# One wait for five chunks and five scatters in a row, in the expert phase of a language-model tower

## The chip, the cores and the metric

The kernel runs on one core of one Trainium2 chip. The metric is the device time of one execution in microseconds (us); the time of a kernel is the median of its runs. Lower is better.

## The reference, cut to what matters

The input is 128 sequences of 128 token numbers, 16384 tokens in all. They go through an embedding, four encoder layers, a gated linear attention block, and a routed feed-forward block with 16 experts. Only the last one is touched by the change:

```python
N = B * S                                   # 16384 tokens of width 128
logits = xf @ switch_w.T + switch_b
probs = jax.nn.softmax(logits, axis=-1)
route_probs = jnp.max(probs, axis=-1)
routes = jnp.argmax(probs, axis=-1)         # one of E = 16 experts
...
capacity = int(CAPACITY_FACTOR * N / E)
keep = pos < capacity
buf = jnp.zeros((E, capacity, D), dtype=xf.dtype).at[routes, pos].set(xf)
y = jnp.einsum('ecd,efd->ecf', buf, expert_w) + expert_b[:, None, :]
gathered = y[routes, jnp.minimum(pos, capacity - 1)]
out = jnp.where(keep[:, None], gathered, xf) * route_probs[:, None]
return out.reshape(B, S, D)
```

Here xf is the layer norm of the tower's output h, and the result is h + out.

## The kernel before, in words

Most of the time goes to the tower: 16 rounds of two streams of 512 tokens each pass through all layers, with an order of work on each engine that is written out by hand (TURNS). At the end of a round the kernel writes a plain result for every token to `out`, and GpSimd scatters one row of 132 numbers for each kept token (the token's values, mean, scale, gate and token number) into a table in DRAM, `slot_rows`, at a place that belongs to the token's expert (L1363, four indirect DMAs for each stream).

The last phase goes through the table by expert: 16 experts of 1280 places, each cut into CHUNKS = 10 chunks of 128 places. Every engine runs a loop over 8 pairs of experts (`Fori(0, E // 2)`) with 20 chunks in its body. There are two buffers, b = 0 for the first expert of a pair and b = 1 for the second: `xin[b]` (the rows; the trace names buffer 0 w1s, whose space it uses), `idp[b]` (ten columns of token numbers) and `yo[b]` (ten finished chunks; the trace names them hid). For each chunk:

- SyncE loads an expert's 660 KB of rows, ahead of time (L404, L409).
- VectorE writes the token numbers of ten chunks at the head of an expert (L1276, after waits for the load and for f_free), then normalises the rows chunk by chunk (L1286).
- TensorE transposes the chunk (L649), ScalarE copies the transpose (L861), TensorE multiplies it with the expert's weights (L655) and adds the bias as a second product (L657).
- VectorE finishes the chunk: product times gate plus the row itself, into `yo[b]` (L1292). This raises f_o by one.
- GpSimd scatters the 128 finished rows to their tokens' places in `out` (L1389), one indirect DMA for each chunk. Places without a token carry an index out of bounds and are skipped.

What sets the order around the scatters are semaphores. f_o starts at 4 and counts finished chunks; TensorE waits for it as well, since a result bank comes free when its chunk is finished. Each scatter adds 16 to f_out[b] when it has landed. SyncE waits for the ten scatters of an expert (L410; L411 in the trace) and then raises f_free[b], for which VectorE waits before it overwrites idp[b] and yo[b] for the next expert in that buffer. SyncE's own order in a pair is: wait for the finished chunks of b, load the next rows into xin[b], wait for the ten landings, raise f_free[b], and the same for the other buffer. After the loop it waits for all landings (L413), and the kernel ends.

A wait on GpSimd goes through the helper `wait_alone` (L345), which adds an increment of a semaphore that nothing waits for:

Of the kernel before, what the change touches and what calls it, by code (L numbers as in the profile page):

```python
# [40 lines left out]
E = 16  # L41
ROW = D + 4
CHUNKS = 10
SLOTS = CHUNKS * P
FAR = 1.0e6
DECAY_MAX = 960.0
# [54 lines left out]
def build(nc, tok, emb, pos, wq, wk, wv, wo, w1, w2, vec, gq, gk, gv, gg, gk1_t, gk2, gb, go, go_t, sw, sb, ew, eb, out):  # L101
# [5 lines left out]
    CAP = int(1.2 * N / E)  # L107
    assert CAP <= SLOTS and E * SLOTS < FAR and N < FAR

    with ExitStack() as ctx:  # L110
        def sbuf(name, shape, dt=F32):
            return ctx.enter_context(nc.sbuf_tensor(name, shape, dt))

        def sem(name):
            return ctx.enter_context(nc.semaphore(name))

        slots_dram = nc.dram_tensor("slot_rows", (E * SLOTS, ROW), F32, kind="Internal").ap()

# [139 lines left out]
        def each(name):  # L258
# [44 lines left out]
        f_o = sem("f_o")  # L303
# [19 lines left out]

        xin = [w1s[:].rearrange("p l f -> p (l f)")[:, 0:CHUNKS * ROW].rearrange("p (c r) -> p c r", r=ROW),
               sbuf("xin1", [P, CHUNKS, ROW])[:]]
        xfn = [eq[0], ek[0], qf[0], kf[0]]
        idp = [sbuf("idp0", [P, CHUNKS], U32), sbuf("idp1", [P, CHUNKS], U32)]
        yo = [hid[b][:].rearrange("p j (a d) -> p (j a) d", d=D)[:, 0:CHUNKS, :] for b in range(2)]

# [10 lines left out]
        def slot_rows(e):  # L340
            return slots_dram[bass.ds(e * SLOTS, SLOTS), :].rearrange("(p c) r -> p c r", p=P)

        alone = {e: sem(f"alone_{e}") for e in ("pool", "dve")}

        def wait_alone(eng, s, value):  # L345

            eng.wait_ge(s, value)
            eng.sem_inc(alone["pool" if eng.engine == nc.gpsimd.engine else "dve"], 1)
# [3 lines left out]
        def _(sp):  # L352
# [8 lines left out]
            with nc.allow_non_contiguous_dma("small operands, once"):  # L361
# [14 lines left out]
                sp.wait_ge(const2, 1)  # L376
                for c in range(E * CHUNKS // 10):
                    sp.dma_start(slots_dram[c * SLOTS:(c + 1) * SLOTS, :].rearrange("(p c) r -> p c r", p=P),
                                 void_row[:].unsqueeze(1).to_broadcast([P, CHUNKS, ROW])).then_inc(void_out, 16)
# [485 lines left out]
        def _(dve):  # L865
# [339 lines left out]
            def slots(it, s):  # L1205
# [8 lines left out]
                if s == STREAMS - 1:  # L1214
# [4 lines left out]
                yield  # L1219
                dve.tensor_scalar(slot_f[s][:], m2[s][:], -float(SLOTS), float(E * SLOTS - 1), ALU.mult, ALU.add) \  # L1220
                    .then_inc(r_slot[s], 1)
# [83 lines left out]
        def _(pool):  # L1305
# [53 lines left out]
            def scatter(it, s):  # L1359
                pool.wait_ge(r_slot[s], it * 7 + 7)  # L1360
                wait_alone(pool, r_dve[s], it * R_DVE + 19)
                for q in range(SEQS):
                    pool.indirect_dma_start(slots_dram, bass.IndirectOffsetOnAxis(ap=slot[s][:, q:q + 1], axis=0),  # L1363
                                            row[s][:, q, :], None, bounds_check=E * SLOTS - 1, oob_is_err=False) \
                        .then_inc(row_out[s], 16)
# [19 lines left out]
            with pool.Fori(0, E // 2) as e2:  # L1385
                for b in range(2):
                    for c in range(CHUNKS):
                        wait_alone(pool, f_o, e2 * (2 * CHUNKS) + b * CHUNKS + c + 5)
                        pool.indirect_dma_start(out, bass.IndirectOffsetOnAxis(ap=idp[b][:, c:c + 1], axis=0),  # L1389
                                                yo[b][:, c, :], None, bounds_check=N - 1, oob_is_err=False) \  # L1390
                            .then_inc(f_out[b], 16)
# [44 lines left out]
```

## Time and profile before

| | |
|---|---|
| time, median of 3 runs | 3142.18 us (3140.16 to 3142.84) |
| profiled execution, span from first to last instruction | 3138.2 us (its own time is not listed beside it) |
| instructions | 34088 |
| TensorE busy, over the span | 2791.8 us (89%) |
| VectorE busy | 1800.8 us (57%) |
| ScalarE busy | 1603.0 us (51%) |
| GpSimd busy | 433.2 us (14%) |
| scatters of the last phase (L1389) | 160, busy 157.2 us, 982 ns each |

A span counts from the first to the last instruction of the core; the time of a run has a little around it. Shares of busy time are over the whole span, and the last phase takes the last 270 us or so of it. In a timeline, the number in brackets is how long the engine sat idle before an instruction, and what the profile names as having ended that; "issue" is time for which it shows no event. SPq and POOLq are the sequencers of SyncE and GpSimd.

### The profile page before, as it was taken

To read this page: it belongs to the slowest core of one execution; us is meant where nothing else is said; L and a number is where in the kernel's file an instruction comes from. 1 tells how busy PE (TensorE), PEld (TensorE's weight loads), DVE (VectorE), ACT (ScalarE), POOL (GpSimd) and SP (SyncE) were. 2 spreads that over 40 slices of the span, in tenths; PEclk is the share of its full clock that TensorE was granted. 3 is DMA by queue.
4 is the path that set the end of the run, shared out by engine and by line. 5 is a ranking of instruction groups with operands and counts; after the bars stand their busy time and mean duration, and the time that the engine had idled before them with its cause. 6 is when DMAs were issued, how large, how long until landed. Compare 5 with 4: busy or idle time off the path is not lost.

```text
span 3138.2 us, 34088 instructions
## 1 busy us (share of the span) xinstructions
PE 2791.8 (89%) x10096; PEld 1645.3 (52%) x10096; DVE 1800.8 (57%) x4146; ACT 1603.0 (51%) x2793; POOL 433.2 (14%) x456
## 2 busy tenths in 40 slices
PE   4899899898999898998989898998989898986998
PEld 3455555555555555555555554555555554544666
DVE  4566565656566565656565655656565656643443
ACT  2465555565555555555655555555556555551111
POOL 1010010202020100102020201002020202013555
PEclk9999999999999999999999999999999999995555
DMA  9100000100000000000000000000010101001111
GB/s 178 31 13 5 3 18 0 21 0 17 3 14 4 10 6 1 16 0 16 0 13 3 13 4 8 8 0 15 0 16 0 12 3 12 4 6 49 60 57 28
DMA packets 60769, 52.47 MB, mean 17 GB/s; under 512 B 12620, under 2 KB 53389, under 8 KB 60545
## 3 DMA queue, kind: packets, MB, share of 16 engines
q1 hardware_dynamic: 47106, 34.81, 4.8%
q0 software_dynamic: 13568, 16.80, 3.8%
q14 instruction: 84, 0.69, 0.1%
q8 instruction: 11, 0.18, 0.0%
HBM read 24.51 MB, written 38.34 MB: 20 GB/s over the span
## 4 chain that ended last, share of the span: by engine, by line
PE 70%; DVE 12%; ACT 11%; issue 6%; SPq 1%; POOL 0%; DMA 0%; DVEq 0%; POOLq 0%; ACTq 0%
PE bank L457 25%; PE bank L531 11%; PE bank L503 7%; PE bank L545 4%; PE bank L498 4%; PE bank L572 4%; PE bank L657 3%; PE bank L564 3%; ACT sq L724 3%; PE bank L487 2%; PE bank L655 2%; ACT rs L732 2%; ACT rs L729 2%; DVE n L1035 2%; PE bank L649 2%
## 5 line engine op out<-in xcount | busy, mean ns | idle before, releaser
L531 PE MATMUL bank<-hid,w2s 128*128 128x512 f32 x1024 | 485.7, 593 | 0.0
L1363 POOL DMA_INDIRECT slot_rows<-row,slot x128 | 130.1, 1016 | 2471.7 <-DVE slot L1230 2435.9
L710 ACT ACTIVATE hid<-bank,zb 128x512 f32<-128x512 f32 x512 | 336.7, 683 | 123.0 <-PE bank L457 121.0
L503 PE MATMUL bank<-sq,mean_all 128*128 128x512 f32 x576 | 317.9, 634 | 87.3 <-ACT sq L724 86.7
L531 PEld LDWEIGHTS bank<-hid,w2s 128*128 128x128 f32 x1024 | 191.9, 189 | 157.0 <-issue 121.6
L457 PE MATMUL bank<-n_hi,up_hi 128*128 128x512 f32 x512 | 239.6, 468 | 38.8 <-DVE n_hi L1040 36.7
L729 ACT ACTIVATE rs<-bank,eps_tower 128x512 f32<-128x512 f32 x256 | 175.7, 686 | 174.7 <-PE bank L503 172.6
L1035 DVE SCALAR_TENSOR_TENSOR n<-bank,zmix,rs 128x512 f32<-128x512 f32 x128 | 95.7, 748 | 254.3 <-ACT rs L732 251.9
L693 ACT ACTIVATE ek<-bank,zcol 128x512 f32<-128x512 f32 x128 | 88.0, 687 | 280.5 <-PE bank L457 280.5
L457 PE MATMUL bank<-n_hi,up_lo 128*128 128x512 f32 x512 | 218.2, 426 | 0.0
L503 PEld LDWEIGHTS bank<-sq,mean_all 128*128 128x128 f32 x576 | 92.6, 190 | 238.0 <-ACT sq L724 228.6
L457 PE MATMUL bank<-n_lo,up_hi 128*128 128x512 f32 x512 | 213.3, 417 | 0.0
L701 ACT ACTIVATE t<-t,eps_attn 128x512 f32<-128x512 f32 x128 | 92.3, 721 | 231.6 <-DVE t L1021 231.6
L1035 DVE SCALAR_TENSOR_TENSOR x<-bank,zdown,rs 128x512 f32<-128x512 f32 x128 | 95.7, 748 | 192.8 <-ACT rs L732 192.7
L732 ACT ACTIVATE rs<-rs 128x512 f32<-128x512 f32 x288 | 180.9, 628 | 7.8
L1389 POOL DMA_INDIRECT out_rows<-hid,idp x160 | 157.2, 982 | 113.8 <-issue 81.7
L498 PE MATMUL bank<-cx,wos 128*128 128x512 f32 x256 | 139.1, 625 | 31.7 <-DVE cx L1030 31.7
L724 ACT ACTIVATE sq<-bank,zdown 128x512 f32<-128x512 f32 x128 | 87.7, 685 | 152.1 <-PE bank L531 152.1
L998 DVE TENSOR_SCALAR ek<-ek 128x512 f32<-128x512 f32 x128 | 54.7, 427 | 185.2 <-ACT ek L693 185.2
L724 ACT ACTIVATE sq<-bank,zmix 128x512 f32<-128x512 f32 x128 | 88.0, 687 | 133.9 <-PE bank L498 133.9
L1344 POOL DMA_INDIRECT rows<-in_emb,idx x136 | 140.5, 1033 | 114.1 <-issue 114.1
L457 PEld LDWEIGHTS bank<-n_hi,up_hi 128*128 128x128 f32 x512 | 101.8, 199 | 95.9 <-DVE n_hi L1040 68.5
(289 smaller groups left out, 5770.9 us busy)
## 6 DMA issues: line engine op xcount, KB each, us to landing
slot_rows<-void_row SPq DMA_DIRECT2D x16, 660.0 KB, 14.1
out_rows<-plain SPq DMA_DIRECT2D x32, 256.0 KB, 2.3
w1s<-slot_rows SPq DMA_DIRECT2D x8, 660.0 KB, 4.0
xin<-slot_rows SPq DMA_DIRECT2D x8, 660.0 KB, 4.0
out_rows<-hid,idp POOLq DMA_INDIRECT x160
rows<-in_emb,idx POOLq DMA_INDIRECT x136, 3.9
slot_rows<-row,slot POOLq DMA_INDIRECT x128, 2.2
w1s<-in_w SPq DMA_DIRECT2D x1, 1024.0 KB, 9.0
```

The lines of the kernel that those rows point to most:

```text
L457: return pe.matmul(out_[:], split_w[w][k][:, l, c], moving[:], start=start, stop=stop)
L498: pe.matmul(banks[s][0][:], wos[:, l, :], cx[s][:], start=False, stop=True).then_inc(s_z[s], 1)
L503: pe.matmul(banks[s][b][:], mean_all[:], sq[s][:], start=True, stop=True).then_inc(s_var[s], 1)
L531: mm = pe.matmul(banks[s][3][:], w2s[:, l, j, :], hid[s][:, j, :], start=False, stop=j == FB - 1)
L710: act.activation(hid[s][:, j, :], banks[s][b][:], ACT.Relu, bias=zb1[:, l, j:j + 1]) \
L724: act.activation(sq[s][:], banks[s][b][:], ACT.Square, bias=shift).then_inc(s_sq[s], 1)
L729: act.activation(rs[s][:], banks[s][b][:], ACT.Ln, bias=eps[:]).then_inc(s_rs[s], 1)
L732: act.activation(rs[s][:], rs[s][:], ACT.Exp, scale=-0.5).then_inc(s_rs[s], 1)
L1035: dve.scalar_tensor_tensor(out=dst, in0=banks[s][b][:], scalar=shift, in1=rs[s][:], op0=ALU.add, op1=ALU.mult).then_inc(s_y[s], 1)
L1344: pool.indirect_dma_start(rows[s][:, q, :], None, emb, bass.IndirectOffsetOnAxis(ap=idx[s][:, q:q + 1], axis=0), bounds_check=VOCAB - 1, o ...
L1363: pool.indirect_dma_start(slots_dram, bass.IndirectOffsetOnAxis(ap=slot[s][:, q:q + 1], axis=0), row[s][:, q, :], None, bounds_check=E * S ...
L1389: pool.indirect_dma_start(out, bass.IndirectOffsetOnAxis(ap=idp[b][:, c:c + 1], axis=0), yo[b][:, c, :], None, bounds_check=N - 1, oob_is_ ...
```

## The change

In the scatter loop GpSimd waits at every fifth chunk alone, and for the fifth chunk from there: before, the scatter of chunk c waits until chunk c is finished; now the first of five (c = 0 and c = 5) waits until chunk c + 4 is finished, and the four behind it have no wait. The increments that go with the waits that are left out go too. The scatters, what they move and the semaphores that they raise stay as they are.

```diff
@@ -41,6 +41,7 @@
 CHUNKS = 10
+GROUP = 5
 SLOTS = CHUNKS * P
@@ -1385,7 +1386,8 @@
             with pool.Fori(0, E // 2) as e2:
                 for b in range(2):
                     for c in range(CHUNKS):
-                        wait_alone(pool, f_o, e2 * (2 * CHUNKS) + b * CHUNKS + c + 5)
+                        if c % GROUP == 0:
+                            wait_alone(pool, f_o, e2 * (2 * CHUNKS) + b * CHUNKS + c + GROUP + 4)
                         pool.indirect_dma_start(out, bass.IndirectOffsetOnAxis(ap=idp[b][:, c:c + 1], axis=0),
                                                 yo[b][:, c, :], None, bounds_check=N - 1, oob_is_err=False) \
                             .then_inc(f_out[b], 16)
```

GpSimd's instructions at the end of the loop's body before, the last three scatters of the second expert (each scatter waits for f_o; the register instruction works out the value of the next wait):

```order
L1389 DMA out_rows<-hid1,idp1 16384x128 [waits f_o]
L347 REGISTER_ALU
L1389 DMA out_rows<-hid1,idp1 16384x128 [waits f_o]
L347 REGISTER_ALU
L1389 DMA out_rows<-hid1,idp1 16384x128 [waits f_o]
L1385 REGISTER_ALU
L1385 COMPARE_AND_BRANCH
```

The same place with the change, the two groups of the second expert:

```order
L1391 DMA out_rows<-hid1,idp1 16384x128 [waits f_o]
L1391 DMA out_rows<-hid1,idp1 16384x128 x4
L348 REGISTER_ALU
L1391 DMA out_rows<-hid1,idp1 16384x128 [waits f_o]
L1391 DMA out_rows<-hid1,idp1 16384x128 x4
L1386 REGISTER_ALU
L1386 COMPARE_AND_BRANCH
```

Four of five scatters have lost their wait and the register instruction ahead of it; no instruction moves on another engine.

## Rows read from the trace of the kernel before

**Rows 1.** The page: the span, and the granted TensorE clock in 40 slices.

```profile
span 3138.2 us, 34088 instructions
...
PEclk9999999999999999999999999999999999995555
```

**Rows 2.** Busy time by stretches: length; PE, PEld, DVE, ACT, POOL busy; granted clock, DMA share, GB/s.

```profile
2903.00:2936.00 33.00, 31.71 (x101) 22.30 (x101) 13.90 (x42) 5.58 (x21) 19.68 (x21) 0.50 0.23 68
3002.00:3035.00 33.00, 31.73 (x101) 22.32 (x102) 13.88 (x42) 5.54 (x21) 19.72 (x21) 0.50 0.17 48
```

**Rows 3.** The chain that ended last, in order of time: start us, us, what.

```profile
2870.03 0.79 PE bank L655 x2
...
2901.58 0.17 DVE idp L1276
...
2902.06 0.49 PE bank L649
...
2902.99 0.79 PE bank L655 x2
...
2904.50 0.40 PE bank L649
...
2906.05 0.41 PE bank L649
...
3100.67 0.79 PE bank L655 x2
```

**Rows 4.** GpSimd's timeline inside a pair: start, us, engine, line, operation, idle before.

```profile
2908.87 0.98 POOL L1389 DMA_INDIRECT out_rows<-hid,idp  x1 [0.57 <-issue]
2910.42 0.98 POOL L1389 DMA_INDIRECT out_rows<-hid,idp  x1 [0.57 <-issue]
```

**Rows 5.** The last rows of the timeline, and SyncE's waits there (us, times, longest).

```profile
3131.63 0.35 DVE L1292 SCALAR_TENSOR_TENSOR hid<-bank,xin 128x128 f32<-128x128 f32 x1 [1.10 <-PE bank L657]
3132.85 0.98 POOL L1389 DMA_INDIRECT out_rows<-hid,idp  x1 [0.47 <-issue]
...
SPq L413 <- DMA out_rows<-hid,idp: 31.3, 1, 31.3
SPq L110 <- PEq L110: 2.9, 1, 2.9
```

**Rows 6.** GpSimd's timeline where it had fallen behind.

```profile
2963.10 0.98 POOL L1389 DMA_INDIRECT out_rows<-hid,idp  x1 [1.66 <-DVE hid L1292]
...
2968.25 1.00 POOL L1389 DMA_INDIRECT out_rows<-hid,idp  x1 [0.30 <-issue]
...
3060.47 0.98 POOL L1389 DMA_INDIRECT out_rows<-hid,idp  x1 [3.24 <-DVE hid L1292]
```

**Rows 7.** The last four scatters of the phase before, and line L1363's landings.

```profile
2857.96 1.02 POOL L1363 DMA_INDIRECT slot_rows<-row,slot  x1 [31.75 <-DVE slot L1230]
2859.28 0.98 POOL L1363 DMA_INDIRECT slot_rows<-row,slot  x1 [0.30 <-issue]
...
2861.86 0.98 POOL L1363 DMA_INDIRECT slot_rows<-row,slot  x1 [0.30 <-issue]
...
DMA to landing us min/median/max: 2.1/2.2/4.7
```

**Rows 8.** Timeline from a pair's last scatter on, and SyncE's wait for its landing.

```profile
2901.55 0.33 SPq L409 DMA_DIRECT2D xin<-slot_rows  x1
...
2902.21 0.98 POOL L1389 DMA_INDIRECT out_rows<-hid,idp  x1 [0.47 <-issue]
...
SPq L411 <- DMA out_rows<-hid,idp: 3.5, 1, 3.5
...
2914.13 0.38 DVE L1276 CAST idp<-xin 128x10 uint32<-128x10 f32 x1
```

**Rows 9.** VectorE's first normalisation of a pair, in two boundaries (timeline).

```profile
2934.61 0.34 DVE L1286 TENSOR_SCALAR eq<-w1s 128x128 f32<-128x128 f32 x1
...
2967.54 0.45 DVE L1286 TENSOR_SCALAR eq<-w1s 128x128 f32<-128x128 f32 x1
```

## The prediction

> **What bounds the kernel now.** I read the page first: a span of 3138.2 us, and a granted TensorE clock that stands at nine tenths nearly to the end and at five tenths in the last slices [rows 1]. Those last slices are the expert phase, the only place that the change touches. A table by stretches of 33 us, one pair of experts each, shows TensorE busy for 31.7 of 33 us at a granted clock of 0.50 (its lower level, 1.2 GHz), and GpSimd for 19.7 [rows 2]. So GpSimd has room, and TensorE has none.
>
> The chain of waits in order of time says the same [rows 3]. Within a pair it is TensorE alone: from one transpose (L649) to the next is 2906.05 - 2904.50 = 1.55 us. Between two pairs it passes through VectorE and ScalarE: the row numbers (L1276) at 2901.58, the first transpose at 2902.06, the first product (L655) at 2902.99. The first product of the first pair starts at 2870.03 and that of the last at 3100.67, so a pair takes (3100.67 - 2870.03) / 7 = 32.95 us. The scatters (L1389) are not in this chain until the last pair, where it follows them for lack of anything later.
>
> GpSimd's own timeline gives its part: a scatter is busy 0.98 us, then GpSimd sits idle 0.57 until the next chunk, so scatters start 1.55 us apart, at TensorE's pace [rows 4]. The "issue" that the row names as releaser is this pacing: the scatter waits for a chunk that VectorE has just finished.
>
> At the very end there is nothing left to hide a scatter [rows 5]. VectorE finishes the last chunk at 3131.63 + 0.35 = 3131.98. The last scatter starts 0.87 later, at 3132.85. SyncE's wait for the landing (L413, 31.3 us long) ends just after 3135.0, and 2.9 us of closing wait bring the span to 3138.2. The last 6.2 us of the kernel are one scatter and what follows it.
>
> **The change, part by part.**
>
> *Removed.* Per pair, 16 of 20 waits for f_o and 16 of 20 increments of a semaphore that nobody reads, 128 of each in all. What can they be worth? If a scatter could start sooner for it, the 0.57 us before each would shrink, but that gap is the wait for the chunk, which stays with TensorE. Where GpSimd had fallen behind and its waits were already met, it started five scatters with wait and increment from 2963.10 to 2968.25, 5.15 / 4 = 1.29 us apart with an idle gap of 0.30 [rows 6]. Scatters of the earlier phase (L1363), which have no wait between them, start 3.90 / 3 = 1.30 us apart with the same 0.30 [rows 7]. With and without wait and increment the spacing is the same, so they are hidden behind the scatter's own 1.29. I take the removal at 0.
>
> *Added: later starts.* The first scatter of a group now waits for the fifth chunk. It starts when the fifth scatter of the group starts before, and the other four follow 1.29 us apart. So each group ends 4 x 1.29 = 5.15 us later than now. Groups come 5 x 1.55 = 7.75 us apart and a group occupies 4 x 1.29 + 0.98 = 6.13, so one is through before the next is due, with 1.6 us to spare.
>
> *Who waits for that, inside the phase.* The landing of ten scatters frees a buffer pair (yo, idp): SyncE waits for it (L410, L411), increments f_free, and VectorE waits for f_free before it writes the row numbers of the expert two further on. For the second expert the last scatter starts at 2902.21, and SyncE's wait, begun when its load was issued at 2901.55 + 0.33 = 2901.88, lasts 3.5 us, to 2905.4; the landing thus took 3.2 [rows 8]. The row numbers that need it are written at 2914.13. Moved by 5.15, the buffer comes free at 2910.5, still 3.6 us early. For the first expert the row numbers are due as many chunks and a boundary later, so its margin is no smaller. SyncE's next load stands behind that wait in program order, and its own wait for f_o comes later still. I take this at 0; the bound above is the fourth rival.
>
> *VectorE beside GpSimd.* At a boundary between pairs the first normalisation (L1286) is on the chain. It took 0.34 us in the boundary at 2934 and 0.45 in the one at 2967, where GpSimd was running five scatters in a row [rows 9]. That is 0.11, seven times 0.8 us, if bursts lay across every boundary. But the third group of a pair starts about 7.75 us before the fourth, at 2894.5, and is through 6.13 later, at 2900.6; the boundary's row numbers come at 2901.58 and the fourth group at 2902.21, as that scatter does now. So 0, with 0.8 as the bound above.
>
> *The end.* The last group starts at 3132.85, as the last scatter does now, and its fifth scatter 5.15 later, at 3138.00. Landing and closing wait follow as before. VectorE has nothing left to do there, as in the rows of the earlier phase, which are the nearest case. Bounds: at the busy time alone the four would take 4 x 0.98 = 3.9 us; at the steady pace of today 4 x 1.55 = 6.2. I take 5.15, the spacing seen twice. The landing of five in a row is not seen in this phase; the nearest row is that of the earlier scatters, a median of 2.2 and at most 4.7 us each while they start 1.3 apart [rows 7], so landings overlap.
>
> The Trainium skill (DMA: Bandwidth & Descriptors, section Anatomy of one DMA) puts a DMA from GpSimd at about 2.0 us fixed plus its bytes over 436 GB/s, most of it the receipt of the write. If a row of scatters paid this each time, an estimate from that page for 64 KB is 2.15 us, and four of them would add 8.6, for 3150.8 us. The page calls it completion latency, which need not be paid in series. What [rows 7] show, starts 1.3 apart against landings of 2.2, decides; the other case is the fourth rival.
>
> *Sum.* 0 + 0 + 0 + 5.15. The profiled execution would go from a span of 3138.2 to 3143.3. Its own time is not shown beside it; the median of the runs is 4.0 us above this span, which I take as what lies around it. The forecast is 3142.18 + 5.15 = **3147.3 us**, 0.16% slower. What a measurement of this kernel can tell from no change is about 0.2%, 6.3 us, so the likeliest outcome is a loss too small to be told.
>
> **The rivals.**
>
> *The scatters hold the chunks back* (faster). Place: the buffer that ten scatters free, for which VectorE's row numbers and with them all chunks wait. Both sides run at 1.55 us, so GpSimd might be the one that leads, with waiting and incrementing in its 0.57. Then 160 x (1.55 - 1.29) = 42 us go and the tail comes on top: 3142.2 - 42 + 5.2 = 3105. It decides if buffers come free after their row numbers are due; they come 8.7 us before, 2905.4 against 2914.13 [rows 8], and [rows 6] show GpSimd at 1.29 with waits and increments. Chance 0.04.
>
> *The end is covered in part* (no change that shows). If the closing 2.9 us were a fixed step that runs beside the scatters, and not behind them, up to its length would be hidden, and the rest of 5.15 is 2.2: 3144.4. Against it: that wait follows SyncE's wait for the landing [rows 5]. Chance 0.06.
>
> *A stall of GpSimd in the last group* (slower by more). Twice in the phase GpSimd paused with work at hand, 1.66 and 3.24 us instead of 0.30 [rows 6]. Today each is made up for before anyone needs the buffer. If one falls into the last five scatters it adds 1.4 to 2.9: 3148.7 to 3150.3. Pauses are two in 160 scatters, but with another stream of instructions they can move. Chance 0.08.
>
> *Landings of a row come one after another* (slower by more). At 2.2 us each [rows 7] the last would land 4 x 2.2 = 8.8 us later than now, for 3151.0, and the buffer would come free at 2902.21 + 5 x 2.2 = 2913.2, just in time. At the 3.2 us of [rows 8] it would come at 2918.2, 4.1 us late in each of seven pairs: 28, and 12.8 at the end, for 3183. The buffers decide once a landing comes 8.7 us later than today. For it: the load of 660 KB that SyncE issues just before the fourth group [rows 8]. Against it: [rows 7], starts 1.3 apart. Chance 0.04.
>
> *VectorE and GpSimd shut each other out* (slower by more). Mechanism here: each boundary's first normalisation would wait for a whole scatter, 0.98 us, seven times 6.9: 3154.2 with the tail. This needs bursts across the boundary, and [rows 9] show 0.11 for it. The Trainium skill (SBUF — State Buffer, section SBUF: two separate sides) tells of such a rule, an exclusive lock on a pair of ports that VectorE and GpSimd share, held for a whole instruction. The 0.45 us row does not bear out a whole instruction. Chance 0.02.
>
> **How the numbers follow.** The forecast keeps 0.76. Its own range runs from the bound of 3.9 us, with the 2.0 that the lowest run lies under the median, to 6.2 with the 0.7 of the highest: 3144 to 3149. The range reaches to the stalls and takes in the 0.8 of the boundaries: 3144 to 3151, which leaves out the first rival, the last two and the edges. Slower by over 0.2% means above 3148.5: a sixth of the forecast's own case (0.13), and the last three rivals (0.14), 0.27 together. Faster by over 0.2%: the first rival, 0.04. Within it: the rest, 0.69.
>
> **What would show it.** In the new profile: a pair still 32.95 us from first product to first product; GpSimd idle in gaps of 1.3 to 1.6 us before each group and 0.30 inside it; SyncE's waits for landings (L411) longer by 5 us, VectorE's row numbers not waiting; after VectorE's last operation five scatters 1.29 apart, and a span near 3143.3. The prediction is wrong if a pair changes by more than 0.1 us, if the spacing in a group is not 1.29, or if the span ends other than about 5.4 us after the last scatter's start.

## The result, and the profile after

Over 20 runs of each, the changed kernel takes 3146.0 us at the median and the kernel before 3141.57: a ratio of 1.0015, 95% interval 1.0009 to 1.0022. That is 4.7 us slower, 2.8 to 6.9; the forecast was 5.15. The loss is real, since the interval lies above 1; at 0.15% it is smaller than the 0.2% that the prediction took as what one measurement can tell. One of the 20 runs of the changed kernel took 5287.77 us at a granted clock of 1.0, against 0.925 to 0.929 in the others; it is left out of the ratio, and why it was so long is not known.

The page of the changed kernel: the span, the granted clock, and the group of the scatters (busy us, mean ns, idle before). Lines of the changed kernel stand one or two further down: its L1391 is the L1389 of the kernel before.

```profile
span 3141.9 us, 33832 instructions
...
PEclk9999999999999999999999999999999999995555
...
L1391 POOL DMA_INDIRECT out_rows<-hid,idp x160 | 158.0, 988 | 117.9 <-DVE hid L1293 75.9
```

The scatters are the same 160 of 0.98 us. The clock still stands at one half in the last phase [rows 1].

GpSimd's timeline around the fourth group of the first pair: start, us, line, operation, idle before.

```profile
2898.34 0.98 POOL L1391 DMA_INDIRECT out_rows<-hid,idp  x1 [0.30 <-issue]
2900.84 0.98 POOL L1391 DMA_INDIRECT out_rows<-hid,idp  x1 [1.52 <-DVE hid L1293]
2902.13 0.98 POOL L1391 DMA_INDIRECT out_rows<-hid,idp  x1 [0.30 <-issue]
...
2905.99 0.98 POOL L1391 DMA_INDIRECT out_rows<-hid,idp  x1 [0.30 <-issue]
2910.64 0.98 POOL L1391 DMA_INDIRECT out_rows<-hid,idp  x1 [3.65 <-DVE hid L1293]
```

In a group the gap is 0.30 us and the starts are (2905.99 - 2900.84) / 4 = 1.29 apart; before a group GpSimd now waits 1.5 to 1.6 us, and 3.65 where the boundary between pairs lies in the wait, a case that the forecast of 1.3 to 1.6 had left out. In the kernel before, the gap was 0.57 at most scatters [rows 4].

The chain that ended last: first products of the first and the last pair.

```profile
2868.66 0.79 PE bank L656 x2
...
3099.18 0.79 PE bank L656 x2
```

A pair takes (3099.18 - 2868.66) / 7 = 32.93 us, against 32.95 [rows 3]. Nothing inside the phase has moved.

The end: VectorE's and GpSimd's last rows of the timeline, then SyncE's waits in the phase (us in total, times, longest).

```profile
3130.14 0.35 DVE L1293 SCALAR_TENSOR_TENSOR hid<-bank,xin 128x128 f32<-128x128 f32 x1 [1.10 <-PE bank L658]
3131.37 0.98 POOL L1391 DMA_INDIRECT out_rows<-hid,idp  x1 [1.52 <-DVE hid L1293]
...
3136.52 0.98 POOL L1391 DMA_INDIRECT out_rows<-hid,idp  x1 [0.30 <-issue]
...
SPq L412 <- DMA out_rows<-hid,idp: 106.8, 14, 8.7
...
SPq L414 <- DMA out_rows<-hid,idp: 32.7, 1, 32.7
SPq L111 <- PEq L111: 2.9, 1, 2.9
```

VectorE is done at 3130.49. The group starts 0.88 later, its fifth scatter 3136.52 - 3131.37 = 5.15 after its first, and the span ends 5.4 after that. From VectorE's last result to the end of the span there are 3141.9 - 3130.49 = 11.41 us, where there were 3138.2 - 3131.98 = 6.22 [rows 5].

The two spans differ by 3.7 and not by 5.2, and the reason lies ahead of the phase: VectorE writes the first row numbers (the token numbers in idp, L1277 here) at 2867.25 here and at 2868.62 in the kernel before, 1.37 us apart, after code that is the same in both. Counted from those row numbers to the end of the span, the phase takes 274.65 us in place of 269.58: 5.07 more. The experiments below are read in this way as well, because it leaves out what runs differ by before the phase; each such phase is that of one profiled execution.

### The profile page after: what moved, and what is told of

Its sections match the earlier page's. It is cut to its first block, busy times and chain, and to the rows that moved or that the text cites. A ratio compares the mean times of both kernels' runs of the same rounds, so it can differ in the third digit from the quotient of the medians.

```text
span 3141.9 us, 33832 instructions
## 1 busy us (share of the span) xinstructions
PE 2790.2 (89%) x10096; PEld 1644.6 (52%) x10096; DVE 1792.4 (57%) x4146; ACT 1604.2 (51%) x2793; POOL 434.5 (14%) x456
## 4 chain that ended last, share of the span: by engine, by line
PE 71%; DVE 12%; ACT 11%; issue 5%; SPq 1%; DMA 0%; DVEq 0%; POOL 0%; POOLq 0%; ACTq 0%
PE bank L458 25%; PE bank L532 11%; PE bank L504 7%; PE bank L546 4%; PE bank L658 4%; PE bank L499 4%; PE bank L573 4%; PE bank L565 3%; ACT sq L725 3%; PE bank L656 2%; PE bank L488 2%; ACT rs L733 2%; PE bank L650 2%; ACT rs L730 2%; DVE n L1036 2%
## 5 line engine op out<-in xcount | busy, mean ns | idle before, releaser
L1391 POOL DMA_INDIRECT out_rows<-hid,idp x160 | 158.0, 988 | 117.9 <-DVE hid L1293 75.9
L999 DVE TENSOR_SCALAR ek<-ek 128x512 f32<-128x512 f32 x128 | 54.4, 425 | 184.5 <-ACT ek L694 184.5
```

## The experiments

The theory: the loss is the tail, four starts of 1.29 us after the last chunk; waits, increments and the later freeing of buffers are hidden. The rivals: something inside the pairs pays; the removed waits were worth something; the margin of the buffers is smaller or larger than said. Where an edit names `scatters(e2, group)`, it is the loop of the changed kernel with GROUP as an argument.

**Five in a row everywhere but in the last pair.**

```diff
+            with pool.Fori(0, E // 2 - 1) as e2:
+                scatters(e2, 5)
+            scatters(E // 2 - 1, 1)
```

> Five in a row in pairs 1 to 7, one wait for each scatter in the last pair. Theory (the loss is the tail alone): the time of the kernel before, within 1 us; last scatter starts 0.87 us after the end of VectorE's last operation; a pair takes 32.93 to 32.95 us. Rival (something inside the pairs pays for the bursts): 3 to 4 us slower than the kernel before, with pairs 0.4 to 0.6 us longer than 32.95.

Measured: ratio to the kernel before 1.0001 (0.9992 to 1.001). The last rows of VectorE and GpSimd in its timeline, and its span:

```profile
3129.80 0.35 DVE L1292 SCALAR_TENSOR_TENSOR hid<-bank,xin 128x128 f32<-128x128 f32 x1 [1.10 <-PE bank L657]
...
3131.02 0.98 POOL L1390 DMA_INDIRECT out_rows<-hid,idp  x1 [0.47 <-issue]
...
span 3136.4 us, 33842 instructions
```

The tail is back to 3136.4 - 3130.15 = 6.25 us, and the phase takes 269.49 us. Seven pairs in eight keep the change, and they cost nothing.

**Five in a row in the last pair alone.**

```diff
+            with pool.Fori(0, E // 2 - 1) as e2:
+                scatters(e2, 1)
+            scatters(E // 2 - 1, 5)
```

> One wait for each scatter in pairs 1 to 7, five in a row in the last pair. Theory (tail alone): the whole loss, 5.2 us against the kernel before, and in the profile five starts 1.29 us apart after VectorE's last operation. Rival (inside the pairs): under 1.5 us slower.

Measured: ratio 1.0019 (1.001 to 1.0029), phase 274.75 us. The last group in its timeline:

```profile
3129.88 0.98 POOL L1390 DMA_INDIRECT out_rows<-hid,idp  x1 [1.53 <-DVE hid L1292]
...
3135.03 0.98 POOL L1390 DMA_INDIRECT out_rows<-hid,idp  x1 [0.30 <-issue]
```

One pair in eight has the change, and the whole loss is there: 5.17 us of phase, 5.15 between these two starts. The two runs together settle where the loss lies.

**Ten in a row.** `scatters(e2, 10)` in all pairs.

> Ten in a row in every pair. Theory: the tail grows to 9 x 1.29 = 11.6 us. The second expert's buffer comes free 11.6 us later than before, some 1.9 us after its row numbers are due, but the first transpose that needs them starts 2.3 us after that, so a pair stays at 32.95 and the loss is 11.6 us in all. Rival (the margin is what the row numbers' start says): about 1.9 us in each of seven pairs on top, 25 us in all, with pairs of 34.9 us.

Measured: ratio 1.0043 (1.0029 to 1.0057), 13.5 us; phase 281.32 us, 11.74 more than before, and pairs of (3105.01 - 2874.28) / 7 = 32.96 us. VectorE's row numbers of a second expert, the normalisation behind them and the transpose that uses it, the same place in the seventh pair, and the row numbers of the first and the last pair (timeline):

```profile
2954.77 0.17 DVE L1276 CAST idp<-xin 128x10 uint32<-128x10 f32 x1 [1.96 <-SPq L411]
2954.86 0.34 DVE L1286 TENSOR_SCALAR qf<-xin 128x128 f32<-128x128 f32 x1
...
2955.46 0.47 PE L649 MATMUL bank<-ident,qf 128*128 128x128 f32 x1
...
3086.89 0.17 DVE L1276 CAST idp<-xin 128x10 uint32<-128x10 f32 x1 [2.38 <-SPq L411]
...
3087.37 0.47 PE L649 MATMUL bank<-ident,qf 128*128 128x128 f32 x1
...
2874.28 0.17 DVE L1276 CAST idp<-w1s 128x10 uint32<-128x10 f32 x1 [11.59 <-DMA w1s<-slot_rows]
...
3105.01 0.17 DVE L1276 CAST idp<-w1s 128x10 uint32<-128x10 f32 x1 [0.20 <-issue]
```

VectorE now does wait for the buffer, 1.89 to 2.38 us in every pair from the second on. TensorE does not notice 1.96: the transpose starts at its turn, 1.55 us after the one before it at 2953.91, and 0.26 us after the normalisation has ended. It notices 2.38: there the transpose comes 1.76 us after the one before it at 3085.61, and that pair takes 33.12 us, where the other six take 32.92 to 32.96. So at a second expert the cover is about 1.96 + 0.26 = 2.2 us longer than the margin at the row numbers, by the distance that VectorE runs ahead of TensorE there.

**Twenty in a row.** One wait for all chunks of a pair.

```diff
+                wait_alone(pool, f_o, e2 * (2 * CHUNKS) + 2 * CHUNKS + 4)
                 for b in range(2):
                     for c in range(CHUNKS):
-                        wait_alone(pool, f_o, e2 * (2 * CHUNKS) + b * CHUNKS + c + 5)
```

> One wait for the twenty chunks of a pair, twenty scatters in a row. Theory: tail of 19 x 1.29 = 24.5 us, and now the first expert's buffer comes free some 14.4 us after the next pair needs it (ten scatters, 11.6, and a landing of 2.2 after the last chunk), so seven pairs take about 47 us in place of 33: 125 us slower in all, about 3267. Rival (buffers still come free in time): 24.5 us slower, pairs of 32.95 us.

Measured: 3267.46 us, ratio 1.0404 (1.0385 to 1.0423); phase 395.75, 126.2 more. Row numbers in the timeline, and the wait of TensorE in the phase:

```profile
2870.35 0.17 DVE L1276 CAST idp<-w1s 128x10 uint32<-128x10 f32 x1 [11.51 <-DMA w1s<-slot_rows]
2917.87 0.17 DVE L1276 CAST idp<-w1s 128x10 uint32<-128x10 f32 x1 [14.80 <-SPq L411]
...
3202.37 0.17 DVE L1276 CAST idp<-w1s 128x10 uint32<-128x10 f32 x1 [14.65 <-SPq L411]
...
PE bank L649 <- DVE eq L1286: 124.0, 8, 15.7
```

Pairs take (3202.37 - 2870.35) / 7 = 47.43 us. This is the case in which the buffers do come free too late, and it looks as the prediction's rival would have looked: VectorE waits for SyncE's f_free, and TensorE for VectorE. Here there is hardly any cover beyond the row numbers: they begin a pair, VectorE does not run ahead there, and of a wait of 14.65 to 14.80 us TensorE pays 47.43 - 32.95 = 14.48. The tail adds 24.8 us, the buffers 7 x 14.48 = 101.4.

**Two waits and two increments at each scatter of the kernel before.**

```diff
                     for c in range(CHUNKS):
-                        wait_alone(pool, f_o, e2 * (2 * CHUNKS) + b * CHUNKS + c + 5)
+                        for _ in range(2):
+                            wait_alone(pool, f_o, e2 * (2 * CHUNKS) + b * CHUNKS + c + 5)
```

> The kernel before with two waits and two increments ahead of each scatter. Theory (waits and increments are hidden behind the scatter before): the time of the kernel before, within 1 us, scatters 1.55 us apart as before. Rival (each wait with its increment costs GpSimd some tenths of a us on the path): slower by 160 times that, 16 us for 0.1 us each.

Measured: ratio 1.0001 (0.9992 to 1.001), phase 269.87 us. Its last rows in the timeline:

```profile
3133.97 0.35 DVE L1292 SCALAR_TENSOR_TENSOR hid<-bank,xin 128x128 f32<-128x128 f32 x1 [1.10 <-PE bank L657]
...
3133.84 0.98 POOL L1390 DMA_INDIRECT out_rows<-hid,idp  x1 [0.57 <-issue]
3135.29 0.98 POOL L1390 DMA_INDIRECT out_rows<-hid,idp  x1 [0.47 <-issue]
```

From VectorE's end at 3134.32 to the last scatter it is 0.97 us, in place of 0.87 [rows 5]: a wait with its increment costs 0.1 us where nothing covers it, once. 160 of them would be 16 us, and 0.29 is what the phase shows. The other 0.2 are no waits: in one boundary the first normalisation, at 2969.76, took 0.55 us in place of 0.34, beside scatters in a row, and that pair takes 33.13 us, where the other six take 32.92 to 32.97.

**The increments put back into the changed kernel.**

```diff
                         if c % GROUP == 0:
                             wait_alone(pool, f_o, e2 * (2 * CHUNKS) + b * CHUNKS + c + GROUP + 4)
+                        else:
+                            pool.sem_inc(alone["pool"], 1)
```

> The changed kernel with the increments put back, one ahead of each scatter without a wait. Theory (an increment costs nothing): the time of the changed kernel, 4 to 5 us slower than the kernel before, scatters in a group 1.29 us apart. Rival (the increments removed had been worth something, and the changed kernel's loss is net of it): slower than the changed kernel, with a spacing over 1.29 us.

Measured: ratio to the kernel before 1.0023 (1.0012 to 1.0035), phase 274.66 us, the 274.65 of the changed kernel. The last group starts at 3134.16 and its fifth scatter at 3139.31, 5.15 apart as without the increments. The increments are worth nothing.

**Four experts in a loop body.** The runs so far say that the phase is TensorE's chain and a tail. What the chain has to spare are the boundaries: a pair takes 32.95 us and its 20 chunks, at 1.55 each, 31.07, which leaves 1.88 for a boundary. This kernel leaves the scatters as before.

```diff
-            with pe.Fori(0, E // 2) as e2:
-                for i in range(2 * CHUNKS + 1):
-                    if i < 2 * CHUNKS:
-                        expert_chunk(e2 * 2 + i // CHUNKS, i % CHUNKS, i)
+            with pe.Fori(0, E // 4) as e4:
+                for i in range(4 * CHUNKS + 1):
+                    if i < 4 * CHUNKS:
+                        expert_chunk(e4 * 4 + i // CHUNKS, i % CHUNKS, i)
...
-                b, c = i // CHUNKS, i % CHUNKS
+                b, c, pair = i // CHUNKS % 2, i % CHUNKS, i // (2 * CHUNKS)
                 if c == 0:
-                    dve.wait_ge(f_in[b], e2 * 16 + 16)
-                    dve.wait_ge(f_free[b], e2 + 1)
+                    dve.wait_ge(f_in[b], e4 * 32 + pair * 16 + 16)
+                    dve.wait_ge(f_free[b], e4 * 2 + pair + 1)
```

> The kernel before, its scatters as they are, with four experts in the body of the loops of TensorE, ScalarE and VectorE instead of two: three boundaries in place of seven. Theory (TensorE's chain sets the phase, 20 x 1.55 = 31.07 us for a pair's chunks and 1.88 for the boundary): 4 x 1.88 = 7.5 us faster than the kernel before. Rival (the boundary is covered by something else, or the longer bodies cost as much in fetching instructions): no change or slower.

Measured: 3136.53 us, ratio 0.9981 (0.9972 to 0.999), 6.0 us faster; the phase takes 262.05 us, 7.53 less.

**Eight experts in a loop body.** The same with `Fori(0, E // 8)` and 8 * CHUNKS chunks.

> As with four experts in a loop body, now eight: one boundary in place of seven, the scatters as in the kernel before. Theory (TensorE's chain sets the phase): 6 x 1.88 = 11.3 us off the phase, from VectorE's first row numbers to the end of the span 269.6 - 11.3 = 258.3 us, and 11.3 us off the time. Rival (longer bodies cost as much in fetching instructions as they save): no more than the 7.5 us of the phase with four experts, or less.

Measured, on another chip than the other experiments and against the kernel before on that chip: 3128.95 us, ratio 0.9958 (0.9944 to 0.9972), 13.2 us faster, 8.8 to 17.6. Its row numbers of the experts 1, 3, 5, 7 and 9 in the timeline, and its span:

```profile
2867.60 0.17 DVE L1276 CAST idp<-w1s 128x10 uint32<-128x10 f32 x1 [11.55 <-DMA w1s<-slot_rows]
2895.68 0.38 DVE L1276 CAST idp<-w1s 128x10 uint32<-128x10 f32 x1
2926.74 0.38 DVE L1276 CAST idp<-w1s 128x10 uint32<-128x10 f32 x1
2957.81 0.16 DVE L1276 CAST idp<-w1s 128x10 uint32<-128x10 f32 x1
2993.77 0.17 DVE L1276 CAST idp<-w1s 128x10 uint32<-128x10 f32 x1 [0.25 <-issue]
...
span 3125.9 us, 34052 instructions
```

The phase takes 3125.9 - 2867.60 = 258.30 us, 11.28 less. Inside the body a pair takes 2957.81 - 2926.74 = 31.07 us, without an idle time before the row numbers; the ninth expert's, at the one boundary that is left, have one. The first pair's 28.08 us and the fourth's 35.96 differ from 31.07 because VectorE runs ahead of TensorE inside a body and not at its start; the four take 126.17 together, which is 4 x 31.07 and one boundary of 1.89. Longer bodies cost nothing that shows here. It is faster than both kernels, and owes nothing to how the scatters wait.

All phases side by side, in us, from VectorE's first row numbers to the end of the span:

| kernel | first row numbers | span | phase | against before | expected |
|---|---|---|---|---|---|
| before | 2868.62 | 3138.2 | 269.58 | | |
| changed, groups of 5 | 2867.25 | 3141.9 | 274.65 | +5.07 | +5.15 |
| last pair single | 2866.91 | 3136.4 | 269.49 | -0.09 | 0 |
| last pair alone grouped | 2865.65 | 3140.4 | 274.75 | +5.17 | +5.2 |
| groups of 10 | 2874.28 | 3155.6 | 281.32 | +11.74 | +11.6 |
| groups of 20 | 2870.35 | 3266.1 | 395.75 | +126.17 | +125 |
| waits doubled | 2870.83 | 3140.7 | 269.87 | +0.29 | 0 |
| increments put back | 2870.04 | 3144.7 | 274.66 | +5.08 | as changed |
| four experts a body | 2874.35 | 3136.4 | 262.05 | -7.53 | -7.5 |
| eight experts a body | 2867.60 | 3125.9 | 258.30 | -11.28 | -11.3 |

## Why the prediction held, point by point

*Removed waits and increments, taken at 0.* Shown: doubling them moves the phase by 0.29 us, of which 0.1 is the last wait and 0.2 a normalisation that met a scatter; putting the increments back moves it by 0.01. The waits alone were not put back into the groups, but scatters start 1.29 us apart with them [rows 6] and without. The reading of the 0.57 us gap as TensorE's pace, and not as the price of waiting, was the step on which the sign of the forecast hung; the rival that the scatters hold the chunks back (3105 us) is out, since a pair stayed at 32.93 us when the gaps inside the groups had gone.

*Buffers that come free later, taken at 0.* Shown by the run with the last pair single. The size was off: the prediction moved a landing of 3.2 us, and SyncE's waits should have grown by 5 us each. They grew from 54.4 to 106.8 us over 14, 3.7 each. In the changed kernel the wait after the load at 2900.18 lasts 7.8 us from 2900.51, so it ends 2.3 us after the last scatter's start at 2905.99, and the row numbers follow at 2912.76, 4.4 us later and not 3.6. That the earlier 3.2 held some of the load of 660 KB beside it would fit. The last scatter of the kernel before, which has no load beside it, points the same way: it starts at 3132.85, and SyncE's wait ends just after 3135.0, about 2.2 later. But no run moved the load, so this stays open.

What the margin means was off as well. The prediction counted to the row numbers; the run with ten in a row shows that at a second expert TensorE first feels a lateness of about 2.2 us more, and the run with twenty that at a pair's first expert it feels nearly all of it.

*The boundary, taken at 0.* Nearly, and on the other side of the bound of 0.8 us slower: it gained 0.12. In one boundary of the kernel before, the first normalisation met scatters in a row and took 0.45 us [rows 9]; with the change it takes 0.34 at every boundary. The row numbers around that pair, in the kernel before and in the changed one, with the normalisation of the latter:

```profile
2967.45 0.17 DVE L1276 CAST idp<-w1s 128x10 uint32<-128x10 f32 x1 [0.21 <-issue]
...
3000.49 0.20 DVE L1276 CAST idp<-w1s 128x10 uint32<-128x10 f32 x1 [0.21 <-issue]
...
2966.09 0.17 DVE L1277 CAST idp<-w1s 128x10 uint32<-128x10 f32 x1 [0.21 <-issue]
2966.17 0.34 DVE L1287 TENSOR_SCALAR eq<-w1s 128x128 f32<-128x128 f32 x1
...
2999.01 0.17 DVE L1277 CAST idp<-w1s 128x10 uint32<-128x10 f32 x1 [0.21 <-issue]
```

The pair took 33.04 us before and takes 32.92 now. With the last pair alone grouped, that boundary keeps its 0.45 and the pair its 33.03. This is why the phase grew by 5.07 and the tail by 5.19. It also answers the rival in which each boundary waits for a whole scatter: with groups of five every first normalisation takes 0.34, and the most that any run shows is the 0.55 with the waits doubled. Which boundary meets a scatter is chance: in the kernel before it was a pause of GpSimd, 1.66 us at 2963.10 [rows 6], that put scatters there.

*The tail, 5.15.* Measured 5.19 as a tail (11.41 - 6.22) and 5.15 from the first start to the fifth. The rival that the closing 2.9 us run beside the scatters is out: that wait is 2.9 again, after the landing. Landings in a row are out as well. The landings of line L1391 in the changed kernel:

```profile
DMA to landing us min/median/max: 2.1/2.2/3.8
```

They take 2.2 us at the median while the starts are 1.29 apart, so they run beside each other. The Trainium skill (DMA: Bandwidth & Descriptors, section Anatomy of one DMA) has about 2 us fixed for such a DMA; the trace agrees with its size, and shows that five in a row pay it once at the end, not five times.

*The sum.* A step that missed, though it changed nothing: the prediction took 4.0 us as what lies around the span. The profiled execution of the changed kernel took 3143.64 us with a span of 3141.9, 1.7 around it, and the runs of both kernels show 1.7 to 1.8. The other 2.2 or so were the distance of one execution from the median. The forecast of 3147.3 lies 1.3 above the measured median; 0.6 of this is the median it started from, 3142.18 in 3 runs and 3141.57 in 20. The first row numbers stand anywhere from 2865.65 to 2874.35 in the ten profiles, after the same code, so most of that scatter comes from before the phase; its cause stays open.

*A stall in the last group* did not come up in the profiled execution. Pauses of GpSimd did, as before: 2.60 us ahead of the scatter at 2967.83, where a wait for that group is 1.52 in other pairs, and it was made up for inside the phase. What they are stays open, and so does whether one falls into the last group in some runs.

## What to carry to other kernels

An idle gap ahead of an instruction that waits for a finished chunk can be the pace of whoever makes the chunk: look for a place in the same trace where the waiting engine had fallen behind, and read the price of waiting there. Handing work over in groups cost nothing here while buffers covered it, and at the end, where nothing did, as many starts as the group has chunks less one; so the last group decides, and the cover ends abruptly (ten in a row cost 11.7 us, twenty 126). Where runs scatter by more than the effect, count from an event at the start of the phase: kernels that should be alike agreed within 0.1 us (274.65, 274.66 and 274.75; 269.58 and 269.49), where the medians of the runs told 2 or 3.

## What the runs showed of the hardware

VectorE became faster beside grouped scatters, nearly all of it off the chain. The normalisation (L1287 now) of some chunks of the second experts, and their row numbers (L1277), by line (ns min/median/max):

```profile
L1287 DVE TENSOR_SCALAR eq<-xin x16: 335/336/339, 2882.9 to 3119.6; 128x128 f32<-128x128 f32 x16
...
L1277 DVE CAST idp<-xin x8: 161/163/164, 2879.8 to 3110.3; 128x10 uint32<-128x10 f32 x8
```

In the kernel before, the first of these groups had a median of 437 ns, and the row numbers of the second expert took 0.38 us [rows 8]; at TensorE's pace of 1.55 us most of them fell on the same part of a scatter. What that part does can be read from starts and ends, here a scatter and a normalisation of the kernel before:

```profile
2915.09 0.98 POOL L1389 DMA_INDIRECT out_rows<-hid,idp  x1 [0.57 <-issue]
...
2915.68 0.44 DVE L1286 TENSOR_SCALAR kf<-xin 128x128 f32<-128x128 f32 x1
```

The normalisation begins 0.59 us after the scatter's start and ends 1.03 after it, just behind the scatter's 0.98. All 117 normalisations that were lengthened in that profile begin 0.47 to 0.67 us into a scatter and end 1.02 to 1.05 after its start, whether this makes them 0.38 or 0.56 long; those that begin up to 0.40 after the start, or 0.78 after it and later, take 0.34. So a scatter does not slow such an operation by a fixed price: one that begins about the scatter's middle ends with the scatter. The finishing operation, which reads a result bank as well (L1293), takes its 0.35 us in the changed kernel even where it begins 0.45 to 0.59 us into a scatter.

The Trainium skill (SBUF — State Buffer, section SBUF: two separate sides) speaks of an exclusive lock on ports shared by the two engines, held for a whole instruction. The trace agrees with a holding up to the scatter's end, and not with one from its start: an operation that ran beside a scatter of 0.98 us was never held for that long, and by the measurement the price is at most 0.25 (the longest normalisation in the changed kernel took 0.58).

At the closest, GpSimd starts scatters 1.28 to 1.29 us apart in all ten profiles, with two waits, one, an increment alone or nothing between them.
